# Small products without a reader in front of waiting TensorE instructions, in the opening of both attention layers

## The edit

`FILL` gives, for each layer, steps of the plan and a number. Ahead of such a step the plan gets `("F", number)`: so many warm-up products on TensorE, into `ps_o`. Nothing else changes. Layer a (True) gets 24 + 9 + 16 + 8 + 5 + 28 + 9 + 8 = 107 of them, layer b (False) 13 + 4 + 9 + 6 + 13 + 4 + 13 + 4 = 66.

```diff
 WARM = {(0, 0): 8, (0, 1): 24}
 LATE = 2
 GIVEN = 2
+FILL = {True: {("VJ", 0): 24, ("M", 0, 0, 0, 0, 0): 9, ("M", 0, 0, 0, 1, 0): 16, ("M", 0, 0, 2, 0, 0): 8, ("M", 0, 0, 3, 0, 0): 5,
+               ("M", 0, 0, 3, 1, 0): 28, ("M", 0, 1, 0, 0, 1): 9, ("S", 0, 0, 0, 2): 8},
+        False: {("M", 0, 0, 0, 0, 0): 13, ("M", 0, 0, 0, 1, 0): 4, ("VJ", 1): 9, ("M", 0, 0, 1, 0, 0): 6, ("M", 0, 0, 2, 0, 0): 13,
+                ("M", 0, 0, 2, 1, 0): 4, ("M", 0, 0, 3, 0, 0): 13, ("M", 0, 0, 3, 1, 0): 4}}
...
+    def fill(y):
+        if y in FILL[extra]:
+            plan.append(("F", FILL[extra][y]))
+
     def both_halves():
         x = pairs[made // 2]
+        fill(x)
         plan.extend([x + (0,), x + (1,)])
...
             plan.extend(laid[k] if k < len(laid) else [])
+            fill(y)
             plan.append(y)
             if k == 0:
-                plan.extend(values(t - 1, extra) if t else [])
+                for v in values(t - 1, extra) if t else []:
+                    fill(v)
+                    plan.append(v)
                 plan.extend(beside)
...
+                fill(("S", g, t, kb, h))
                 plan.append(("S", g, t, kb, h))
```

## The computation

```python
x = x + attn_a(layernorm(x), Wq, bq, Wk, bk, Wv, bv, Wo, bo)   # RoPE, 4 kv heads
x = x + ffn(layernorm(x), gate, up, down)                      # NVFP4 weights, 2048 wide
x = x + attn_b(layernorm(x), Wq, Wk, Wv, Wo)                   # 16 heads, no RoPE
x = x + ffn(layernorm(x), gate, up, down)
# attention: softmax(mask(q k^T / 4)) v, causal over 2048 positions
```

## Where the time went without the edit

| | |
|---|---|
| median of 3 runs | 1717.76 us (1716.34 to 1721.33) |
| the profiled execution, its time | 1715.61 us |
| its span, first to last instruction | 1713.8 us |
| TensorE busy | 1622.4 us, 95% |
| VectorE busy | 1148.4 us, 67% |
| ScalarE busy | 950.1 us, 55% |
| GpSimd busy | 544.9 us, 32% |
| TensorE's mean granted clock | 0.980 of full speed |

### Profiler output for the unedited kernel

One profiled execution on the slowest core, in us unless ns is written; L12 is line 12 of the kernel. 1 busy time (PEld: TensorE's weight loads), 2 busy tenths in 40 slices (PEclk: granted clock), 3 DMA queues, 4 the chain that ended last, 5 costly groups with the idle time before them and its releaser, 6 DMA issues. The chain is left out here.

```text
span 1713.8 us, 33133 instructions
## 1 busy us (share of the span) xinstructions
PE 1622.4 (95%) x13534; PEld 1065.5 (62%) x13534; DVE 1148.4 (67%) x1670; ACT 950.1 (55%) x1889; POOL 544.9 (32%) x454
## 2 busy tenths in 40 slices
PE   6799999999999989999997999999999998999998
PEld 5454444554445568888885644455544456888887
DVE  6448988688876366554746589877888645755454
ACT  2225677766787624444432357877678763444443
POOL 5212667787778413333330010000000000333333
PEclk9789999999999999999999999999999999999999
DMA  5114316115102060000004242340510104200000
GB/s 139 51 33 57 54 47 111 48 40 93 47 25 80 34 277 24 1 1 1 1 0 148 75 57 44 38 63 2 70 32 2 39 2 201 96 13 1 13 13 12
DMA packets 50491, 89.34 MB, mean 52 GB/s; under 512 B 20921, under 2 KB 35001, under 8 KB 48073
## 3 DMA queue, kind: packets, MB, share of 16 engines
q1 hardware_dynamic: 45560, 70.99, 17.6%
q0 software_dynamic: 4256, 15.78, 2.9%
q10 hardware_dynamic: 528, 0.52, 0.1%
HBM read 58.17 MB, written 28.84 MB: 51 GB/s over the span
## 5 line engine op out<-in xcount | busy, mean ns | idle before, releaser
L1177 DVE TENSOR_REDUCE chunk_max<-ring 128x2 f32<-128x1024 f32 (+3 forms) x640 | 669.4, 1063 | 163.0 <-PE ring L909 105.4
L1072 ACT ACTIVATE probs<-ps_s 128x512 f32<-128x512 f32 (+3 forms) x1280 | 619.4, 535 | 263.2 <-PE ps_s L940 144.4
L1497 POOL TENSOR_TENSOR inter_lo<-inter,inter_hi 128x512 fp32r<-128x512 f32 x128 | 165.8, 1295 | 838.6 <-ACT inter_hi L1447 838.6
L935 PE MATMUL ps_s<-xnt 64*128 64x512 f32 (+3 forms) x640 | 240.6, 427 | 5.8 <-ACT probs L1072 5.6
L909 PE MATMUL ring<-xnt 63*128 63x512 f32 (+3 forms) x640 | 210.8, 450 | 25.5 <-DVE chunk_max L1177 7.2
L935 PE MATMUL ps_s<-region_rounded 64*128 64x512 f32 (+3 forms) x640 | 228.4, 440 | 4.5 <-ACT probs L1072 4.2
L909 PE MATMUL ring<-region_rounded 63*128 63x512 f32 (+3 forms) x640 | 226.1, 428 | 5.0 <-DVE chunk_max L1177 4.0
L935 PEld LDWEIGHTS ps_s<-xnt 64*128 64x128 f32 x640 | 107.4, 187 | 123.9 <-ACT probs L1072 99.8
L1428 ACT ACTIVATE gelu_a<-ps_g 128x512 f32<-128x512 f32 x128 | 76.6, 599 | 194.1 <-PE ps_u L87 194.0
L954 PE MATMUL ps_o<-probs,region_plain 128*32 128x256 f32 (+1 forms) x2304 | 177.2, 379 | 1.3 <-ACT probs L1072 1.3
L954 PE MATMUL ps_o<-probs,unit_plain 128*32 128x256 f32 (+2 forms) x2176 | 176.5, 396 | 1.8 <-ACT probs L1072 1.8
(11 more groups left out here) (209 smaller groups left out, 2852.6 us busy)
## 6 DMA issues: line engine op xcount, KB each, us to landing
w_mlp<-w_scr SPq DMA_DIRECT2D x32, 768.0 KB, 14.7
w_scr<-region_rounded POOLq DMA_DIRECT2D x16, 768.0 KB, 3.8
region_rounded<-q_scr SPq DMA_DIRECT2D x24, 256.0 KB, 8.4
q_scr<-region_rounded SPq DMA_DIRECT2D x16, 192.0 KB, 2.4
xnt<-q_scr SPq DMA_DIRECT2D x12, 256.0 KB, 8.2
xnt<-w_scr SPq DMA_DIRECT2D x4, 768.0 KB, 5.5
q_scr<-region_rounded SPq DMA_DIRECT2D x8, 384.0 KB, 3.6
k_scr<-region_rounded SPq DMA_DIRECT2D x8, 384.0 KB, 3.6
```

The costliest lines, as they stand in the source:

```text
L935: op = pe.matmul(out[:, 0:TW - w0], kt[g][shifted[h % 2], (h // 2) % NKP, kb * P:(kb + 1) * P], qt[g][shifted[h % 2], h // 2, t * TW + w0: ...
L1072: act.activation(pr[n % NPR][:, h, w0:TW], src[:, 0:TW - w0], ACT.Exp, scale=SCALE).then_inc(s_e, 1)
L1177: dve.tensor_reduce(mp[rank[y[1:3]] % 2][:, qb, 2 * p:2 * p + 2, c], ring[n % 2][:, :, 0:w], AX.X, ALU.max).then_inc(s_rd, 1)
L1497: pool.tensor_tensor(il[n % NI][:, :], ti[n % 2][:, :], ih[n % NI][:, :].bitcast(F32), ALU.subtract).then_inc(s_il, 1)
```

## Forecast, written ahead of the run

TensorE, busy 95% of the span, was taken as the bound, losing its clock after waits. Layer a's 14.3 us plus layer b's 4.8 gave 19.1 us less, so 1699 us, range 1694 to 1709.

## On the chip

Change in run time: -1.1%.

The changed kernel takes 1698.59 us (median of 6 runs, 1693.91 to 1707.95) against 1718.01 us (6 runs, 1715.47 to 1721.33). The ratio is 0.9892, 95% interval 0.9864 to 0.9919, that is 18.6 us less, between 13.9 and 23.4. Forecast were 1699 and a gain of 19.1. The profiled execution has a span of 1698.2 us, 15.6 less than before.

What follows compares the result with a forecast made beforehand.

Steps and rivals of the forecast that it cites:

- The mechanism: In both openings, filling TensorE's waits keeps its clock full, so the stages behind run at full speed; 19.1 us in all.
- fast twin: The same stage's work at full clock, used to price each slow stage: relayout with projection 3.66 us against 6.56 at half.
- The sum in layer a: Layer a's opening: six stage gains of 2.2, 2.9, 1.6, 2.7, 2.8 and 2.1 us, sum 14.3 us.
- The last term: Layer a, stage from 100.75 to 106.06 us: 1.6 us, plus 0.5 from the stretch ahead of it, so 2.1.
- The fifth: Layer a, stage from 84.71 to 91.15 us: falls from 6.44 to 3.66 us, a gain of 2.8.
- GpSimd as the next bound: Layer a's first stage: GpSimd's sum for the projection becomes next bound, cutting the gain from 2.8 to 2.2 us.
- The row of maxima: End of layer a's opening: DMA row for the first scores keeps 2.0 us for landing; cost taken as 0, at most 2.8.
- The thirteen ahead of M(0,0,3,0,0): Layer b's opening: this M had no wait and starts 1.4 us later; the next M's wait takes that up.
- The price of a fill: One added product costs 0.105 us at full clock, from warm-up spacing; all 173 uncovered would cost 18.2 us.
- the rival "slower": Both openings: fills issued at 1.2 GHz cost 0.20 us each and overrun the waits; 1730 us, chance 0.04.
- The rival that something is given back later: After the shortened opening, a later stage where VectorE paces the ring returns two thirds of the gain; 1711 us, chance 0.05.
- The rule that spoke against the size: Whole kernel: skill puts ramp penalty below 1% of span, leaving 17 us and about 1701, against the trace's 1.4%.

## Looking back

### Why the prediction was right

**The mechanism** holds: waits filled, clock kept, stages at their fast twin's length. The runs with the groups one instruction later, with 32 columns and with half the number show that it takes the work, and in the wait.

**The sum in layer a**, measured from the first projection on, so that the 0.68 us by which this execution began it later drops out: the M instruction behind the first stage moved up 2.23 us (predicted 2.2), behind the second 5.2 (5.1), behind the third 6.7 (6.7), behind the fourth 9.8 (9.4), the first score 12.3 (12.2), the first score behind PJ(3,1) 15.1 (14.3). The last term was 2.8 and not 2.1: the stretch ahead of the stage gave 1.1 us where I had taken 0.5, above even the 0.9 that I had called the most (VectorE's idle time in it). The fifth was smaller than its fast twin says, 4.13 us instead of 3.66, since a wait of 0.5 us for chunk_max appeared in it.

**GpSimd as the next bound** in the first stage, seen in its order of time: the sum begins where the copy before it ends, and there is no idle time.

```profile
43.35 0.30 POOL L1165 COPY unit_plain<-region_plain 128x128 f32<-128x128 f32 x1
43.60 1.29 POOL L1158 TENSOR_TENSOR region_plain<-region_plain 128x512 f32<-128x512 f32 x1
```

**The row of maxima** did not hold the scores. Its issue ends 2.24 us before the first score (2.0 predicted), and the warm-up products ahead of the score end without idle time.

```profile
77.45 1.17 SPq L815 DMA_DIRECT2D xnt<-max_row  x2
...
80.86 0.51 PE L951 MATMUL ps_s<-xnt 64*128 64x512 f32 x2
```

**Layer b**: 4.5 us against 4.8. VJ 1 gained 1.4 us (1.6 predicted), PJ(2,0) 1.6 (1.5), VJ 2 1.5 (1.7). The thirteen ahead of M(0,0,3,0,0) made it 1.4 us later and the M behind it not at all, as worked out. The six ahead of M(0,0,1,0,0) cost nothing: 0.2 us of waiting for the copy are left behind them.

**Small slips in the working.** The price of a fill comes out a little low: the 22 products in 2.30 us count two that began ahead of the window. Their starts lie 0.109 us apart at full clock and 0.213 at half, which makes 18.9 us of the 173 instead of 18.2 and leaves every group within its wait. In the rival "slower" the 0.9 us for VJ 1 should be 0.6, as the wait at that place was 1.2 us. Nothing hangs on either.

**What was mis-sized.** "Everything behind the openings starts earlier by the same amount" is true of most segments without a fall or stall; they agree to 0.1 us. But the rest is not the same from run to run. The clock also falls behind the openings: 23.9 us at half in layer a (6.8 of them ahead of and in the stage of PJ(3,1), which the sum has) and none in layer b in the trace of before, 20.5 and 13.7 in the trace after. The stretch behind layer b's opening has 482.55 us in one and 487.80 in the other, and that eats the gain of layer b in this pair of traces: -12.3 + 0.7 - 4.5 - 0.1 - 4.5 + 5.2 = -15.5 us, the 15.6 of the spans (the terms are layer a's opening, what came before it, layer a behind it, the first feed-forward, layer b's opening, and what lies behind). The rival that something is given back later is thus wrong for layer a and right in effect for layer b, though not by VectorE pacing the ring but by stalls that nothing in the trace of before announced.

**How much of the total was luck.** The forecast was 14.3 us for layer a and 4.8 for layer b. By themselves the timings show 18.1 us (14.6 to 21.5) for layer a and 0.7 and 2.4 us for layer b, neither clear of zero. So 1699 came out partly because two errors cancel. Two segments far behind the openings account for much of both. One in layer a, from the R at 383.7 us to the next, is 49.8 and 51.4 us long in the two traces of before and again 49.8 and 51.4 with layer b's fills alone, with 7 to 10 us of it at half clock; with all of layer a's fills ahead of it, it is 48.6 and 46.0 in the changed kernel, 47.4 with layer a alone and 45.9 without the 28. One in layer b, the segment of the stall, is 43.2 us in both traces of before and 42.9 with layer a alone; it is 44.4 and 44.7 in the changed kernel and 48.9 and 47.1 with layer b alone. Nothing in the prediction sized either.

**The rule that spoke against the size.** The Trainium skill, "TensorE: Matmul & The Clock Gate", section "What's actually happening", puts the penalty of the ramp below 1% of a typical kernel's span; as an estimate from that figure, the change would have left 1701. The interval, 1.1% with 0.8 to 1.4 around it, does not tell the two apart. The section also says that the number of slow products changes from run to run, and with this the traces agree: 58.6 to 61.8 us for one and the same unfilled opening. It also gave the filled openings a second use that I had not priced, since they repeat.

### What to carry to other kernels

Where TensorE waits again and again for a microsecond or more and the stage behind runs at half clock, products without a reader in front of the waiting instruction cost nothing up to the length of the wait and win back, in that stage, the difference between it and its fast twin. Price each wait and fill it: half the fill lost some 40% of the gain of layer a's opening, double the fill cost 7.6 us of it, and one instruction too late made the kernel slower than before. Look next at the engine that feeds the wait. Judge such a change by two measures: the length between fixed events in the traces tells whether the mechanism works, since a median over a whole kernel carries falls elsewhere of the same size, and the median tells whether the gain reaches the end. In layer a both did; in layer b only the first.

### What the runs showed that I had not expected

TensorE can stand still for 3.1 us in the middle of a PV step with nothing to wait for, while the DMA engines are full with loads. What such a stall and the fall behind it cost was 3.9 and 5.7 us of one segment. The same segment has a stall in all ten traces with fills in layer b: 1.2 and 1.5 us in the changed kernel, 1.4 without the 28, 2.1 to 3.4 in the others. (In the first three the profile names ScalarE as releaser; in the changed kernel's first trace that result was 0.6 us old when TensorE went on.) With the 24 ahead of VJ 0 alone it is 0.8 us, and neither trace of the kernel before nor the one with layer a's fills alone has any of over 0.5 us. So what stands earlier in the stream bears on it.

The traces point at the loading of instructions. DMA queue 8 carries packets of the kind "instruction", 16 KB each, and their number follows TensorE's instructions:

```profile
q8 instruction: 104, 1.70, 0.4%
...
q8 instruction: 105, 1.72, 0.4%
...
q8 instruction: 107, 1.75, 0.4%
```

These are the kernel before, the changed kernel and twice the number. In all eleven traces with the stall, TensorE goes on 3.2 to 3.7 us after the start of one of these packets, which took 1.8 to 1.9 us; with layer b alone the packet starts at 1234.2 us, the stall at 1234.8 and TensorE again at 1237.8. I read it as TensorE having run out of loaded instructions. No run moved the packets by themselves, so this is a reading of traces that agree, and not shown.

Products with a block of zeros as their 64 columns of weights hold the clock as the others do (1.00 against 0.76 in the same window, one trace each). So a wait can be filled even while the only free buffer is being summed into.
